# Two of four groups of shared experts moved behind the expert tiles in the last stage of a decoder kernel

## What was changed

Groups 0 and 1 of the shared experts stay ahead of the tiles; groups 2 and 3 are issued on TensorE around the last tile pair and behind it, with their ScalarE and DVE parts behind those of the tiles. The high and low parts of two groups are held at once, so that those of groups 2 and 3 are made ahead of the tiles, and the buffer of the second rows read back moves to the place of the expert weights. The tiles wait for the shared sums of the first two groups only. POOL adds the two rows of each token that were read back, and DVE adds that sum to `x`.

```diff
--- before.py
+++ after.py
@@ -2158,11 +2158,11 @@
             STEPS = 4
             PAIRS = TILES // 2
             f32 = lambda v: v.bitcast(F32)
-            hs = nc.alloc_sbuf_tensor_at("h6_parts", [P, NH], F32R, offset=odd_at)[:, :].rearrange("p (c k t) -> p c k t", c=2, k=KD)
+            hs = nc.alloc_sbuf_tensor_at("h6_parts", [P, 2 * NH], F32R, offset=odd_at)[:, :].rearrange("p (s c k t) -> p s c k t", s=2, c=2, k=KD)
             wh6, wl6 = (nc.alloc_sbuf_tensor_at(name, [P, SH * NWE], F32R, offset=odd_at + 4 * at)[:, :].rearrange("p (e k m i) -> p e k m i", e=SH, m=2, k=KD)
-                        for name, at in (("w6_high", NH), ("w6_low", NH + SH * NWE)))
+                        for name, at in (("w6_high", 2 * NH), ("w6_low", 2 * NH + SH * NWE)))
             w = carver(arena[0])
-            w(NH + 2 * SH * NWE)
+            w(2 * NH + 2 * SH * NWE)
             gate = w(SH * T4, "p (s t) -> p s t", s=SH)
             act_s = w(SH * T4, "p (s t) -> p s t", s=SH)
             hT_t = w(2 * T4, "p (s j k t) -> p s j k t", s=2, j=2, k=KD)
@@ -2185,8 +2185,10 @@
             target = w(TILES).bitcast(U32)
             y_back = work[:, route_at - NB * D:route_at].rearrange("p (b n) -> p b n", b=NB)
             w(NB * D)
-            y_back = [y_back, nc.alloc_sbuf_tensor_at("y_second", [P, NB * D], F32, offset=odd_at)[:, :].rearrange("p (b n) -> p b n", b=NB)]
-            b_gate, b_up, b_down = bank[0:2], bank[2:4], bank[4:6]
+            y_back = [y_back, nc.alloc_sbuf_tensor_at("y_second", [P, NB * D], F32, offset=even_at)[:, :].rearrange("p (b n) -> p b n", b=NB)]
+            assert NB * D <= E * KD * 2 * P
+            b_gate, b_up, b_down = bank[0:2], (bank[3], bank[2]), bank[4:6]
+            EARLY = 2
             b_tp, b_gu, b_a, b_y = bank[6:8], bank[0:2], bank[2], bank[4:6]
             r, zeroed = RouteSems(sem), sem("zeroed")
             gate_ps, up_ps, gate_sb, prod, down, acc = (sem(n) for n in ("gate_ps", "up_ps", "gate_sb", "prod", "down", "acc"))
@@ -2198,7 +2200,7 @@
             meta, meta_step = sem("tile_meta"), sem("tile_meta_step")
             y_out = [sem(f"y_out{k}") for k in range(8)]
             y_in = [sem(f"y_in{g}") for g in range(NG)]
-            summed, finished, stored = sem("summed"), sem("finished"), sem("stored")
+            both, finished, stored = sem("both"), sem("finished"), sem("stored")
             MAPPED = STEPS + 12
             LAST = NG - 1
             block = blocks.enter_context(nc.Block())
@@ -2239,7 +2241,7 @@
                         wait_past(pe, free, SH * g + s - 1)
                         terms = [(wt, part, k) for wt, part in ((wh6, 0), (wh6, 1), (wl6, 0)) for k in range(KD)]
                         for j, (wt, part, k) in enumerate(terms):
-                            t = nc.tensor.matmul(ps[s][:, :], wt[:, s, k, m, :], hs[:, part, k, :],
+                            t = nc.tensor.matmul(ps[s][:, :], wt[:, s, k, m, :], hs[:, g % 2, part, k, :],
                                                  start=(j == 0), stop=(j == len(terms) - 1))
                         t.then_inc(done, 1)
 
@@ -2261,10 +2263,6 @@
                 shared_up(1, 0)
                 shared_up(1, 1)
                 shared_down(1)
-                for g in range(2, NG):
-                    shared_up(g, 0)
-                    shared_up(g, 1)
-                    shared_down(g)
 
                 def transpose_rows(q):
                     pe.wait_ge(t_in[q % 4], 32 * (q // 4 + 1))
@@ -2276,6 +2274,8 @@
                     t.then_inc(t_ps, 1)
 
                 def gate_up(q, which):
+                    if q == 0:
+                        pe.wait_ge(prod, SH * EARLY)
                     pe.wait_ge(t_sb, q + 1)
                     wait_past(pe, prod_t, q - 1)
                     for j in range(2):
@@ -2293,6 +2293,8 @@
                     t.then_inc(a_ps, 1)
 
                 def tile_down(q, which):
+                    if q == 0:
+                        pe.wait_ge(acc, QUAD * EARLY)
                     pe.wait_ge(a_sb, q + 1)
                     wait_past(pe, yt_sb, 2 * (q - 1))
                     for j in range(2):
@@ -2301,25 +2303,36 @@
                     m.then_inc(yt_ps, 1)
 
                 pe.wait_ge(plan, MAPPED)
-                pe.wait_ge(acc, QUAD * NG)
                 which = {}
                 transpose_rows(0)
-                for q in range(PAIRS + 2):
+                for q in range(PAIRS):
                     if q + 1 < PAIRS:
                         transpose_rows(q + 1)
-                    if q < PAIRS:
-                        which[q] = [pe.value_load(expert_i[0:1, 2 * q + j:2 * q + j + 1], min_val=0, max_val=E - 1) for j in range(2)]
-                        gate_up(q, which[q])
-                    if 1 <= q <= PAIRS:
+                    which[q] = [pe.value_load(expert_i[0:1, 2 * q + j:2 * q + j + 1], min_val=0, max_val=E - 1) for j in range(2)]
+                    gate_up(q, which[q])
+                    if q >= 1:
                         transpose_act(q - 1)
                     if q >= 2:
                         tile_down(q - 2, which[q - 2])
+                tile_down(PAIRS - 2, which[PAIRS - 2])
+                transpose_act(PAIRS - 1)
+                pe.wait_ge(prod_t, PAIRS - 1)
+                shared_up(2, 0)
+                tile_down(PAIRS - 1, which[PAIRS - 1])
+                pe.wait_ge(prod_t, PAIRS)
+                pe.wait_ge(a_sb, PAIRS)
+                shared_up(2, 1)
+                shared_up(3, 0)
+                pe.wait_ge(yt_sb, TILES)
+                shared_down(2)
+                shared_up(3, 1)
+                shared_down(3)
 
             @block.scalar
             def _(act):
                 def high_h(g):
-                    act.wait_ge(up_ps, SH * g)
-                    nc.scalar.activation(hs[:, 0], hT[:, :, ds(g * T4, T4)], ACT.Copy).then_inc(h_hi, 1)
+                    wait_past(act, up_ps, SH * (g - 1))
+                    nc.scalar.activation(hs[:, g % 2, 0], hT[:, :, ds(g * T4, T4)], ACT.Copy).then_inc(h_hi, 1)
 
                 def gates(g):
                     for s in range(SH):
@@ -2332,10 +2345,11 @@
                 for s in range(SH):
                     nc.scalar.activation(wh6[:, s], wgu6[:, E + s], ACT.Copy).then_inc(w_hi, 1)
                 exp_logits(act, r, 0)
-                for g in range(NG):
-                    gates(g)
-                    if g + 1 < NG:
-                        high_h(g + 1)
+                gates(0)
+                high_h(1)
+                high_h(2)
+                gates(1)
+                high_h(3)
 
                 def store_hT(q):
                     act.wait_ge(t_ps, q + 1)
@@ -2353,12 +2367,14 @@
                     if q + 1 < PAIRS:
                         store_hT(q + 1)
                     silu_gate(q)
+                gates(2)
+                gates(3)
 
             @block.vector
             def _(dve):
                 def low_h(g):
                     dve.wait_ge(h_hi, g + 1)
-                    nc.vector.tensor_tensor(hs[:, 1], hT[:, :, ds(g * T4, T4)], f32(hs[:, 0]), ALU.subtract).then_inc(h_lo, 1)
+                    nc.vector.tensor_tensor(hs[:, g % 2, 1], hT[:, :, ds(g * T4, T4)], f32(hs[:, g % 2, 0]), ALU.subtract).then_inc(h_lo, 1)
 
                 def product(g, s):
                     dve.wait_ge(gate_sb, SH * g + s + 1)
@@ -2424,12 +2440,11 @@
                 assert MAPPED == at + 9
                 add_shared(0)
 
-                for g in range(1, NG):
-                    product(g, 0)
-                    product(g, 1)
-                    if g + 1 < NG:
-                        low_h(g + 1)
-                    add_shared(g)
+                product(1, 0)
+                product(1, 1)
+                low_h(2)
+                add_shared(1)
+                low_h(3)
 
                 def describe(g):
                     at = 4 * g
@@ -2485,12 +2500,22 @@
                     if q >= 2:
                         weigh_y(q - 2)
 
-                for g in range(NG):
+                def finish(g):
                     blocks4 = slice(4 * g, 4 * g + 4)
-                    dve.wait_ge(y_in[g], 32)
-                    nc.vector.tensor_tensor(x[:, blocks4, :], x[:, blocks4, :], y_back[0][:, blocks4, :], ALU.add).then_inc(summed, 1)
-                    dve.wait_ge(summed, g + 1)
-                    nc.vector.tensor_tensor(x[:, blocks4, :], x[:, blocks4, :], y_back[1][:, blocks4, :], ALU.add).then_inc(finished, 1)
+                    dve.wait_ge(acc, 4 * g + 4)
+                    dve.wait_ge(both, g + 1)
+                    nc.vector.tensor_tensor(x[:, blocks4, :], x[:, blocks4, :], y_back[0][:, blocks4, :], ALU.add).then_inc(finished, 1)
+
+                product(2, 0)
+                product(2, 1)
+                add_shared(2)
+                product(3, 0)
+                finish(0)
+                product(3, 1)
+                finish(1)
+                finish(2)
```

(6 more changed lines are left out.)

## The program it belongs to

```python
B, S, H = (4, 128, 256)
E, K, I, N_SHARED, RATIO = 16, 2, 128, 2, 0.1

def _swiglu(x, wg, wu, wd):
    return jax.nn.silu(x @ wg) * (x @ wu) @ wd
shared = _swiglu(x, wg_s, wu_s, wd_s) * RATIO
affinity = jax.nn.sigmoid(jnp.einsum('bsh,eh->bse', x, centroids))
biased = affinity + gate_bias
_, top_idx = jax.lax.top_k(biased, K)
top_aff = jnp.take_along_axis(affinity, top_idx, axis=-1)
weights = top_aff / (top_aff.sum(-1, keepdims=True) + EPS)
mask = (jax.nn.one_hot(top_idx, E, dtype=x.dtype) * weights[..., None]).sum(-2)
routed = jnp.zeros_like(x)
for e in range(E):
    routed = routed + mask[..., e:e + 1] * _swiglu(x, wg[e], wu[e], wd[e])
return shared + routed
# the caller: x = x + _L1_ffn_ref(_layernorm(x, axis=-1), ...)
```

## Where the time went without the edit

| what | us |
|---|---|
| time, median of 3 runs | 1484.36 |
| lowest and highest | 1481.18, 1484.39 |
| profiled execution, its time | 1483.98 |
| profiled execution, its span | 1482.2 |
| PE busy | 1341.5 (91%) |
| DVE busy | 1051.1 (71%) |
| ACT busy | 796.5 (54%) |
| POOL busy | 624.1 (42%) |

### One profiled run, no edit

How to read it: one execution, slowest core, us unless ns; L and a number is a source line. 1 busy time by engine, 2 the same in 40 slices (tenths; PEclk the granted TensorE clock), 3 DMA queues, 4 the chain that set the end, 5 groups by cost and what they waited for, 6 DMA issues and landing times. The chain is left out here.

```text
span 1482.2 us, 28139 instructions
## 1 busy us (share of the span) xinstructions
PE 1341.5 (91%) x7986; PEld 1060.8 (72%) x7986; DVE 1051.1 (71%) x3488; ACT 796.5 (54%) x2289; POOL 624.1 (42%) x624
## 2 busy tenths in 40 slices
PE   5887899999999999799889998799999999988992
PEld 2565677777777777578767776678888888866882
DVE  4887688888888888658678887544546555566564
ACT  3344566666666666566367776455545545431230
POOL 4442566666666666244434344011221323223352
PEclk9999999999999999899989999899999999999996
DMA  7002000000000000190099100430000100002456
GB/s 265 16 0 89 3 7 7 4 5 6 4 4 5 5 4 6 59 319 15 7 349 322 48 1 2 139 95 0 15 1 1 37 9 11 19 11 77 114 160 213
DMA packets 57619, 90.82 MB, mean 61 GB/s; under 512 B 5408, under 2 KB 52000, under 8 KB 56096
## 3 DMA queue, kind: packets, MB, share of 16 engines
q1 hardware_dynamic: 53680, 79.06, 16.9%
q0 software_dynamic: 3840, 10.56, 1.9%
HBM read 76.95 MB, written 46.86 MB: 84 GB/s over the span
## 5 line engine op out<-in xcount | busy, mean ns | idle before, releaser
L2131 POOL TENSOR_TENSOR arena_odd<-arena_odd,work 128x512 f32<-128x512 f32 x64 | 66.5, 1038 | 235.9 <-DVE work L2064 235.8
L1986 ACT ACTIVATE arena_odd<-arena_odd,work 128x128 f32<-128x128 f32 x256 | 99.6, 390 | 118.1 <-DVE work L2055 118.1
L1027 ACT ACTIVATE work<-bank,work 128x128 f32<-128x128 f32 x256 | 113.8, 454 | 58.0 <-DVE work L1117 58.0
L1077 DVE CUSTOM_DVE_ANT_0 work<-work 128x128 f32<-128x128 f32 x512 | 127.6, 303 | 13.6 <-ACT work L1015 5.7
L1923 PE MATMUL bank<-work,arena_odd 128*128 128x256 f32 x512 | 121.2, 379 | 1.4 <-ACT arena_odd L1993 1.4
L929 PEld LDWEIGHTS bank<-ident,work 128*128 128x128 f32 x768 | 88.4, 141 | 43.1 <-issue 43.0
L929 PE MATMUL bank<-ident,work 128*128 128x128 f32 x768 | 106.5, 275 | 4.8 <-POOL work L1214 3.2
L2049 DVE TENSOR_TENSOR arena_odd<-bank,arena_odd 128x512 f32<-128x512 f32 x64 | 44.3, 691 | 93.5 <-PE bank L1899 93.4
L1923 PEld LDWEIGHTS bank<-work,arena_odd 128*128 128x128 f32 x512 | 96.3, 189 | 17.4 <-ACT arena_odd L1993 2.7
L1890 PE MATMUL bank<-h_parts,fold_qk_parts 128*128 128x512 f32 x384 | 103.9, 407 | 4.1 <-DVE h_parts L2034 4.1
L1614 POOL TENSOR_TENSOR work<-work 128x512 f32<-128x512 f32 x64 | 67.8, 1081 | 91.5 <-DVE work L1649 91.5
(11 more groups left out here) (296 smaller groups left out, 3810.7 us busy)
## 6 DMA issues: line engine op xcount, KB each, us to landing
h_rows<-in_pad_rows SPq DMA_DIRECT2D x16, 2080.0 KB, 32.4
work<-h_rows SPq DMA_DIRECT2D x48, 130.0 KB, 2.4
x_resid<-in_x SPq DMA_DIRECT2D x4, 512.0 KB, 5.4
arena_even<-in_L_xattn_Wq SPq DMA_DIRECT2D x1, 2048.0 KB, 7.7
arena_even<-in_L_xattn_Wo SPq DMA_DIRECT2D x1, 2048.0 KB, 16.3
arena_odd<-in_L_ffn_w_gate_up SPq DMA_DIRECT2D x1, 2048.0 KB, 8.6
arena_odd<-in_wqT SPq DMA_DIRECT2D x1, 2048.0 KB, 8.8
arena_odd<-in_L_xattn_Wo SPq DMA_DIRECT2D x1, 2048.0 KB, 11.3
```

What stands on the lines that cost most here:

```text
L1027: a = nc.scalar.activation(prob[:, q % 2, h, :], bank[b_S][:, h * P:h * P + P], ACT.Exp, bias=nmx[:, g:g + 1], scale=rq[:, g:g + 1], accum ...
L1077: t = nc.vector.tensor_tensor_reduce(junk[:, h, :], v, v, 1.0, 0.0, ALU.mult, ALU.add, ssq[:, QUAD * q + h:QUAD * q + h + 1])
L1986: a = nc.scalar.activation(prob[:, u % 4, h, :], prob[:, u % 4, h, :], ACT.Exp, bias=nmx[:, u % 4, h:h + 1], accum_out=z[:, u % 4, h:h + 1])
```

## On the chip

The kernel now needs 0.58% less time.

| | before | after |
|---|---|---|
| median of 5 runs, us | 1482.26 (1481.18 to 1484.39) | 1474.55 (1473.41 to 1474.75) |
| span of the profiled execution, us | 1482.2 | 1472.9 |
| PE busy, us | 1341.5 | 1342.9 |
| DVE busy, us | 1051.1 | 1049.7 |
| POOL busy, us | 624.1 | 635.1 |

The ratio after to before is 0.9942, 95% interval 0.9931 to 0.9953: the kernel is 0.58% faster, some 8 us. The forecast was 14.6 us; the measured time lies just above the upper bound of its range. (The two further runs of before moved its median from 1484.36 to 1482.26.)

The account below looks back on a forecast made before the run. TensorE was taken to bound the kernel where the change acts; -15.9 us for the tiles' earlier start, +0.8 for the read-back sums and +0.5 for DVE's queue gave -14.6, so 1469.8 us, range 1466 to 1474.5.

Parts of the forecast that it names:

- -15.9: Start of the expert tiles on TensorE: they move forward by 15.9 us, not 23, because their rows must land first.
- +1.3: Behind the last scatter: 0.8 us more for POOL's and DVE's sums, and 0.5 that DVE's queue may add.
- Rows, not TensorE, bound the start of the tiles: Ahead of the first expert matmul: four row loads must have landed, at 1361.0, so 15.9 of 23 us can go.
- The first tiles run at full speed: First expert tiles on TensorE: the sum held no us for a lower clock after some 5 us idle.
- route to a slower kernel: First tiles at half clock, POOL's sums and shared groups ending behind the read-back: 32 us, time 1502; slower given 0.03.
- From the fourth landing to the first expert matmul: Ahead of the tiles on TensorE: some 0.8 us for transposes and the copy, so the start is about 1361.8.
- The last tile's results still come in time: At the end: half a shared up, 2.7 us, delays results to 1459.3, still ahead of the last scatter at 1460.29.
- POOL's sums cost their own length: Behind the last landing: POOL's 128x1024 sum about 2.08 us, then DVE's 1.23, 0.8 more than two DVE sums.
- The order of DVE's queue: At the end of DVE's queue: the last shared sums stand ahead of the last finish and may add 0.5 us.

## Looking back

### Why the prediction was right in direction and nearly twice too large

**What made the kernel faster.** The expert tiles no longer stand behind two groups of shared work on TensorE, and the last row scatter starts 96.4 us after the last common point (the down product of group 1) instead of 109.3, 13.0 us sooner. Behind the last scatter, 4.3 us were lost: 2.9 because POOL's and DVE's sums hold each other up, 1.4 to the order of DVE's queue. The net is 8.7 us in the trace, and 7.7 us or 0.58% in the medians. The forecast had -15.9 and +1.3, 14.6 us in all.

**Rows, not TensorE, bound the start of the tiles: right.** The forecast said that of the 23 us between the start of group 2 and the first expert matmul only part could go, since four row loads must have landed, at 1361.0. They landed at 1360.51 in a trace in which the down product of group 1 starts 0.6 us sooner: right within 0.1 us. Part of that was luck. The loads were issued 1.13 us apart and not 1.02 (the 8.16 us in which eight are issued hold only seven intervals), and the fourth landed 2.1 us after its issue and not 2.4; the two errors of 0.3 us cancel.

Of the two groups, the first gave nearly all. With group 2 back in front, and the sums of group 3 ahead of all final sums in DVE's queue, the stretch up to the last scatter was 97.6 us against 96.4, and with the stretch behind it 119.05 against 119.15. Of group 2's 10.4 us on TensorE some 7.4 lay within the wait for rows and cost nothing there. The other 3.0 came back when it was moved, but 1.8 of them were lost again to the clock, the next step.

**The first tiles run at full speed: wrong, 1.8 us.** The forecast put the fall of the clock only into its route to a slower kernel, at ten tile pairs and 32 us, and not into the sum. It happened, and was small: after 4.3 us without work, and 0.6 us of transposes behind them, TensorE was granted 0.50 (the lower level, 1.2 GHz) from 1360 to 1366 us and 1.00 behind that, and the first eight expert matmuls took 3.75 us instead of 1.99. With 24 useless matmuls in the wait the granted clock stayed at 1.00, those eight took 1.99 us, and the way to the last scatter was 1.77 us shorter. By the Trainium skill, "TensorE: Matmul & The Clock Gate", section "What's actually happening", the array has two clock levels, the half one being what idleness leads to and activity lifts; this trace agrees, with 0.50 behind the idle stretch and 1.00 where it had stayed busy.

**From the fourth landing to the first expert matmul: 0.8 us forecast, 1.9 measured.** The 0.8 us rested on no row, and the chain of the kernel before already spoke against it: there the last transposes took 0.64 us, ScalarE's copy 0.61, and another 0.42 passed in which TensorE waited for nothing that the profile shows, 1.7 in all. In the changed kernel it was 1.13 for the transposes, at half the clock, 0.61 for the copy, and under 0.1 us behind them. With the useless matmuls, at the full clock, it was 0.67, 0.61 and 0.49, so the whole stayed at 1.8. TensorE's queue reads the two expert numbers between the transposes and the expert matmuls, but no run took that away, so what sets these 1.8 us stays open.

**The last tile's results still come in time: right.** Half a shared up went ahead of the last tile's down, and its rows were ready at 1445.25, ahead of the last scatter at 1446.75. POOL's pace of 1.26 us a scatter set that.

**POOL's sums cost their own length: wrong.** The forecast took 2.08 us for a POOL sum and 1.23 for DVE's behind it, 0.8 us in all over the two DVE sums of before. The 2.08 was twice a row of 128x512 that multiplies by a broadcast factor; a POOL sum of 128x1024 takes 2.34 us alone. That is the small part. While POOL adds group g + 1, DVE adds group g to the residual, and then both get longer. With the POOL sums put into the kernel before and nothing else, POOL's rose to 3.24 us and DVE's from 1.22 to 3.35, the stretch behind the last scatter grew by 2.87 us, and the kernel was slower by 0.21% (0.11 to 0.30%). With DVE kept off until POOL was done, all four POOL sums took 2.34 and all four DVE sums 1.22 us, with the read-back landing beside POOL's as ever. With DVE doing all eight sums in the changed kernel, the stretch behind the last scatter was 2.31 us shorter and the kernel took 1470.99 us. The Trainium skill, "SBUF — State Buffer", section "Who interferes with whom", has this as a rule: a DVE instruction with two SBUF inputs contends with a GpSimd instruction that reads SBUF, the ports they share are an exclusive lock, and the order of issue decides who waits. The trace of the changed kernel agrees: POOL's third sum took 2.34 us, DVE's, started 0.15 us behind it, took 3.29, and POOL's fourth, started under that one, took 3.28; the long ones stay a little below 2.34 + 1.22 = 3.56.

**The order of DVE's queue: right in kind, too small, 1.4 us for 0.5.** In the changed kernel the last four shared sums, 1.41 us, stand behind the third final sum, and the fourth can't start before them. With only group 3 moved and its sums ahead of all final sums, POOL adding as before, the stretch behind the last scatter was 21.42 us instead of 22.77. That is what POOL's sums alone made of it, 21.35. So the two terms simply add up: 2.87 for POOL's sums and 1.4 for the queue are the 4.29 that were lost. With DVE doing both sums the stretch was 1.98 us longer than before, of which 1.3 is the queue: the sums of the last group began 1.3 us after its rows had landed. The other 0.7 is a read-back that ended later in that execution, which did not recur in a second kernel with the same end (1.06 us longer than before, the hold-up again 1.3).

**The sum.** The way to the last scatter missed by 2.9 us (1.8 for the clock, 1.1 for the way to the first matmul), the stretch behind it by 3.0 (2.0 for POOL's sums, 0.9 for the queue). That is 5.9 of the 6.9 us by which the medians missed; the other microsecond is the difference between the traces and the medians. With the useless matmuls and with DVE doing both sums, in one kernel, the two stretches together were 13.4 us shorter than before, near the 14.6 of the forecast, and the ratio of the times was 0.9917 (0.9901 to 0.9934).

### What to carry to other kernels

Before work is moved from in front of a stage to behind it, find the next thing that the stage waits for. What lies within that wait is free where it is; moving it gains nothing there, and the idle time that it leaves can let the granted clock fall. Here the second group moved gave 1.25 us in front, where it would have given 3.0 at the full clock, and one group moved did as much as two. When work is handed to POOL while DVE streams two SBUF operands, price both at what they take side by side, not at what a row shows of either alone. At the end of a kernel, the last items of an in-order queue should be those that the last transfer releases, with all else ahead of them.

### What the runs showed of the hardware

- A float32 sum of 128x1024, both inputs in SBUF, took 2.34 us on POOL and 1.22 on DVE alone; side by side in the changed kernel up to 3.28 and 3.35 us, the one that started second being the long one. Transfers that landed meanwhile changed nothing. A DVE product of 128x512 with one input in PSUM took 0.68 us beside a POOL sum, as it did alone.
- After 4.3 us without work TensorE's granted clock fell to 0.50 and eight expert matmuls took 3.75 us instead of 1.99; useless matmuls in the gap kept it at 1.00.
